# Roots of the norms by power on GpSimd, constants by GpSimd, silu from the exponential, and a new order on every engine, in a fused scan and local attention kernel

### What does this kernel compute?

```python
mod = (silu(c) @ wmod).reshape(32, 6, 1, -1)      # sa, ca, ga, sb, cb, gb
ga = (2 * (ga >= 0) - 1) * maximum(abs(ga), 0.25)  # gb likewise
h = layernorm(x) * (1 + ca) + sa
x = x + ga * scan_block(h)
h = layernorm(x) * (1 + cb) + sb
x = x + gb * attn_ffn(h)

def scan_block(x):
    x_in, z = tanh(x @ W_in[:128].T), sigmoid(x @ W_in[128:].T)
    dt = sigmoid((x_in @ W_x[0]) * W_dt[:, 0] + b_dt)
    a = exp(-softplus(dt))
    y = scan(h = a * h + (1 - a) * x_in)
    return layernorm(y * z) * gamma + beta + x

def attn_ffn(x):                                   # two layers
    h = shift_token(x)
    q, k, v = split(h @ wqkv)                      # 8 heads of 64
    q, k = rotary_xpos(l2norm(q) * qs, l2norm(k) * ks)
    x = x + local_attention(q, k, v, window=64) @ wo
    h = layernorm(shift_token(x)) * lg + lb
    a, g = split(h @ w1 + b1)
    return x + (a * gelu(g)) @ w2 + b2
```

### What does the change do?

Seven parts. GpSimd takes the root of some norms: it adds epsilon and raises to the power -0.5, for two of the four first norms (b_rstd0.2, b_rstd0.3), two of the eight norms within the scan block (b_rstd1.0, b_rstd1.3) and all eight of the feed-forward part (c_root), where the Newton steps and the square are gone; the other roots stay on ScalarE. GpSimd does the memsets, and three of the four gate products b_g. The silu is c / (1 + exp(-c)) in place of the tanh. The halves that the tanh form needed, and the factor -0.5 of the feed-forward input, are gone. The first modulation b_h.0 moves to VectorE, b_h.1 and b_h.2 to ScalarE, and the gate vectors are copied by ScalarE. ScalarE loads tables twelve times. The order of all four lists and the PSUM banks are new; the products of the constant tile ahead of banks are 68 in place of 110.

```diff
 "tensor":
-        mod_mm.0@0+18~0 b_T0.0@1+5~1 outer_mm.0@0 b_x.0@2+1~2 b_z.0@3 b_T0.1@4 b_T0.2@5 gate_mm.0@6+1~6 b_dtmm.0@3
-        b_x.1@0 b_x.2@2 b_z.1@3 b_dtmm.1@0 b_z.2@1 b_dtmm.2@2 b_rows1.0@0 b_cols1.0@0+25~7 b_rows1.1@1 b_rows2.0@0+2~7
-        b_rows1.2@2 b_cols2.0@0+15~7 b_cols1.1@1 b_T0.3@0+7~7 q_proj0.0@3 b_rows2.1@1 b_cols1.2@2 b_x.3@5 q_proj1.0@6
+        mod_mm.0@0+18~0 b_T0.0@0+6~1 outer_mm.0@1 b_x.0@2+6~2 b_z.0@3 b_T0.1@4 b_dtmm.0@2 b_x.1@1 gate_mm.0@5 b_z.1@3
+        b_T0.2@5 b_dtmm.1@1 b_x.2@2 b_rows1.0@1 b_dtmm.2@2+1~6 b_T0.3@3 b_z.2@6 b_x.3@2 b_z.3@0 b_cols1.0@1+1~7
+        b_dtmm.3@0 b_rows1.1@2 b_rows2.0@1 b_cols2.0@1+19~7 b_cols1.1@2 b_rows1.2@5 b1_mm.0@6 b_rows2.1@2 q_proj1.0@0
...
 "scalar":
-        table_sig.0 half_tanh.0 table_exp.0 b_ln0.0 b_rstd0.0 b_h.0 b_ln0.1 b_rstd0.1 b_ln0.2 b_rstd0.2 table_sig.0
-        b_tanh.0 b_gate.0 b_dt.0 b_decay.0 b_tanh.1 b_xs.0 b_tanh.2 b_dt.1 b_decay.1 b_gate.1 b_dt.2 b_gate.2
-        b_decay.2 table_exp.0 b_ln1.0 b_rstd1.0 wq_hi.0 b_ln1.1 b_ln0.3 b_rstd0.3 b_ln2.0 b_rstd2.0 b_rstd1.1 h_hi.0
+        table_exp.0 c_exp.0 b_rstd0.0 b_rstd0.1 table_sig.0 b_tanh.0 b_h.1 b_dt.0 b_gate.0 b_decay.0 mod_raw.0
+        b_tanh.1 b_h.2 b_dt.1 b_gate.1 b_tanh.2 b_decay.1 b_xs.0 b_dt.2 b_decay.2 b_xs.1 b_gate.2 b_tanh.3 b_gate.3
+        wq_hi.0 table_exp.0 b_rstd2.0 b_rstd1.1 b_xs.2 table_sig.0 b_dt.3 h_hi.0 b_decay.3 table_exp.0 b_rstd1.2
...
-        s_exp1.6 kT0.7 qT1.7 kT1.7 v_sb1.7 c_hi.4 pT00.6 c_ln.5 pT01.6 c_rstd.5 c_r2.5 s_exp0.7 oT1.6 s_exp1.7
-        table_gelu.0 c_gelu0.4 c_gelu2.4 c_gelu1.4 table_exp.0 c_ln.6 pT11.7 c_rstd.6 c_r2.6 table_gelu.0 c_gelu0.5
+        v_sb1.7 kT1.7 oT1.5 oT0.5 pT00.6 pT01.6 pT11.6 s_exp0.7 s_exp1.7 pT00.7 pT01.7 pT10.7 table_gelu.0 c_gelu1.4
...
 "gpsimd":
-        b_xh.0 wq_lo.0 b_xh.1 b_xh.2 rot_set.0 b_xh.3 rot_set.1 rot0.0 h_lo.1 qk_clip.0 qk_na.0 qk_nb.0 qk_nc.0
+        consts_set.0 b_rstd0.2 b_rstd0.3 b_g.0 b_rstd1.0 b_xh.0 b_xh.1 b_g.2 wq_lo.0 b_g.3 rot_set.0 b_xh.2 qk_clip.0
+        b_xh.3 h_lo.1 qk_na.0 qk_nb.0 rot0.0 qk_nc.0 k_unit1.0 q_unit1.0 k_unit0.0 b_rstd1.3 qk_clip.1 q_unit0.0
...
+        h_lo.3 qk_na.2 qk_nb.2 qk_nc.2 q_unit1.2 s_norm0.1 q_unit0.2 k_unit1.2 s_norm1.1 rot0.3 qk_clip.3 c_root.0
+        qk_na.3 qk_nb.3 qk_nc.3 q_unit0.3 s_norm0.2 s_norm1.2 rot_set.1 wq_lo.1 c_root.1 h_lo.4 c_root.2 rot1.4
...
 # ScalarE
-                f(ctanh[:], cTs[:], ACT.Tanh, scale=0.5).then_inc(sig["half_tanh"], 1)
+                f(c_e[:], cTs[:], ACT.Exp, scale=-1.0).then_inc(sig["c_exp"], 1)
...
-                f(c_root_row[:, u % SEQS, :], c_mv[:, u % SEQS, :, 1], ACT.Ln, bias=biases[:, 0:1]).then_inc(sig["c_ln"], 1)
-                f(r, r, ACT.Exp, scale=-0.5).then_inc(sig["c_rstd"], 1)
-                f(c_newton_row[:, b, :], c_root_row[:, b, :], ACT.Square).then_inc(sig["c_r2"], 1)
...
 # VectorE
-                v.scalar_tensor_tensor(csilu[:], ctanh[:], 1.0, cTs[:], ALU.add, ALU.mult).then_inc(sig["silu_set"], 1)
+                v.tensor_scalar(c_e[:], c_e[:], 1.0, None, ALU.add).then_inc(sig["silu_set"], 1)
+                v.reciprocal(c_e[:], c_e[:]).then_inc(sig["silu_set"], 1)
+                v.tensor_tensor(csilu[:], c_e[:], cTs[:], ALU.mult).then_inc(sig["silu_set"], 1)
...
-                v.scalar_tensor_tensor(n, c_mv[:, u % SEQS, :, 1], LN_EPS, n, ALU.add, ALU.mult).then_inc(sig["c_newton"], 1)
-                v.scalar_tensor_tensor(n, n, -3.0, c_root_row[:, u % SEQS, :], ALU.add, ALU.mult).then_inc(sig["c_newton"], 1)
...
 # GpSimd
+            def consts(u):
+                g.memset(exponent[:], -0.5)
+                g.memset(ln_eps[:], LN_EPS)
+                g.memset(norm_bias[:], NORM_SHIFT / 2 * LN2)
+                for edge in (0, L):
+                    g.memset(X[:, :, edge:edge + 1], 0.0)
+                for edge in (0, L + 1):
+                    g.memset(oT[:, :, :, edge:edge + 1], 0.0)
+                    g.memset(gel[:, :, :, edge:edge + 1], 0.0)
+                g.memset(gel[:, :, 2, 1:L + 1], 1.0).then_inc(sig["consts_set"], 1)
+            def root(out, variance, eps, name, u):
+                g.tensor_scalar(out, variance, LN_EPS, None, ALU.add).then_inc(sig[eps], 1)
+                pool.wait_ge(sig[eps], u + 1)
+                g.tensor_tensor(out, out, exponent[:].broadcast_to([128, TILES]), ALU.pow).then_inc(sig[name], 1)
+            def c_root(u):
+                pool.wait_ge(sig["c_moments"], 2 * u + 2)
+                root(c_root_row[:, u % SEQS, :], c_mv[:, u % SEQS, :, 1], "c_eps", "c_root", u)
+            def b_gated(u):
+                B = scan_work(u)
+                pool.wait_ge(sig["b_scan"], u + 1)
+                pool.wait_ge(sig["b_gate"], u + 1)
+                g.tensor_tensor(B["gate"], B["gate"], B["decay"], ALU.mult).then_inc(sig["b_g"], 1)
```

More of the change, by code:

```diff
@@ new lines @@
+        b_T0.2@5 b_dtmm.1@1 b_x.2@2 b_rows1.0@1 b_dtmm.2@2+1~6 b_T0.3@3 b_z.2@6 b_x.3@2 b_z.3@0 b_cols1.0@1+1~7
+        b_dtmm.3@0 b_rows1.1@2 b_rows2.0@1 b_cols2.0@1+19~7 b_cols1.1@2 b_rows1.2@5 b1_mm.0@6 b_rows2.1@2 q_proj1.0@0
+        q_proj0.0@6 b_rows1.3@5 v_proj0.0@2 b_cols2.1@4 b_cols1.2@3 b_rows2.2@3 v_proj1.0@2 q_proj0.1@6 v_proj1.1@4
+        q_proj1.1@0 b_cols2.2@3 kT_mm1.0@4 b1_mm.1@2 qT_mm1.0@3 kT_mm0.0@4 s_mm1.0@3 qT_mm0.0@6 s_mm0.0@6+5~7
+        q_proj0.2@0 b_cols1.3@5+12~2 q_proj1.2@2 b_rows2.3@5 qT_mm0.1@4 kT_mm0.1@6 pT_mm11.0@7 pT_mm10.0@4 s_mm0.1@0
@@ new lines @@
+        kT_mm1.1@6 b_cols2.3@5 qT_mm1.1@7 v_proj0.1@4 pT_mm00.0@5 pT_mm01.0@2 oT_mm1.0@7 s_mm1.1@3 q_proj0.3@6
+        v_proj0.2@5 oT_mm0.0@2 q_proj1.3@0 v_proj1.2@5 wo_mm.0@2 kT_mm0.2@6 pT_mm00.1@3 qT_mm1.2@2 qT_mm0.2@4
+        c_rows.0@6 kT_mm1.2@7 pT_mm01.1@2 pT_mm11.1@4 pT_mm10.1@3 s_mm0.2@0 oT_mm0.1@2 oT_mm1.1@7 s_mm1.2@3 c_cols.0@6
+        v_proj0.3@2 v_proj1.3@5 qT_mm0.3@0 wo_mm.1@7 kT_mm0.3@1 c_up2.0@6 kT_mm1.3@5 qT_mm1.3@7 pT_mm01.2@2
+        pT_mm00.2@3 c_up1.0@5 pT_mm10.2@1 pT_mm11.2@3 c_up0.0@6 c_rows.1@5 s_mm0.3@0 s_mm1.3@2 c_down.0@6 oT_mm1.2@7
@@ new lines @@
+        oT_mm0.2@6 c_cols.1@5 q_proj1.4@0 wo_mm.2@6 c_up2.1@5 c_up0.1@7 c_rows.2@6 c_up1.1@4 pT_mm00.3@2 q_proj0.4@0
+        pT_mm01.3@3 v_proj1.4@4 c_cols.2@7 c_down.1@6 c_up0.2@7 c_up1.2@5 c_up2.2@6 q_proj0.5@3 pT_mm10.3@5
+        pT_mm11.3@2 q_proj1.5@0 oT_mm0.3@2 oT_mm1.3@5 c_down.2@6 wo_mm.3@5 kT_mm0.4@3 qT_mm0.4@4 v_proj0.4@2
+        c_rows.3@3 s_mm0.4@4 kT_mm1.4@2 qT_mm1.4@0 v_proj0.5@1 s_mm1.4@6 q_proj0.6@0 c_cols.3@3 v_proj1.5@4 c_up2.3@3
+        c_up0.3@5 c_up1.3@2 q_proj1.6@0 pT_mm01.4@6 qT_mm0.5@4 pT_mm00.4@7 kT_mm1.5@3 kT_mm0.5@5 qT_mm1.5@2 c_down.3@7
@@ new lines @@
+        pT_mm10.4@3 pT_mm11.4@5 s_mm0.5@0 s_mm1.5@4 oT_mm1.4@7 oT_mm0.4@6 q_proj0.7@2 qT_mm1.6@7 wo_mm.4@0 q_proj1.7@6
+        pT_mm00.5@1 pT_mm01.5@4 qT_mm0.6@0 kT_mm0.6@5 v_proj1.6@2 c_rows.4@0 v_proj0.6@4 s_mm0.6@2 kT_mm1.6@4
+        pT_mm11.5@1 pT_mm10.5@6 v_proj0.7@7 s_mm1.6@4 oT_mm0.5@6 oT_mm1.5@1 kT_mm0.7@7 qT_mm0.7@2 v_proj1.7@3
+        qT_mm1.7@7 kT_mm1.7@2 s_mm0.7@4 s_mm1.7@2 pT_mm00.6@6 pT_mm01.6@1 pT_mm11.6@7 c_cols.4@0 pT_mm10.6@6
+        oT_mm0.6@1 oT_mm1.6@6 wo_mm.5@7 wo_mm.6@1 pT_mm00.7@0 c_rows.5@7 c_up0.4@2 pT_mm01.7@1 c_up1.4@0 pT_mm10.7@3
@@ new lines @@
+        pT_mm11.7@1 c_rows.6@4 oT_mm0.7@5 oT_mm1.7@1 c_cols.5@7 c_up2.4@3 wo_mm.7@1 c_cols.6@7 c_up0.5@0 c_rows.7@1
+        c_up1.5@4 c_up1.6@7 c_up0.6@3 c_up2.5@2 c_down.4@4 c_cols.7@2 c_up2.6@1 c_down.5@0 c_up0.7@3 c_up1.7@4
+        c_up2.7@0 c_down.6@1 c_down.7@3""",
+    "scalar": """
+        table_exp.0 c_exp.0 b_rstd0.0 b_rstd0.1 table_sig.0 b_tanh.0 b_h.1 b_dt.0 b_gate.0 b_decay.0 mod_raw.0
+        b_tanh.1 b_h.2 b_dt.1 b_gate.1 b_tanh.2 b_decay.1 b_xs.0 b_dt.2 b_decay.2 b_xs.1 b_gate.2 b_tanh.3 b_gate.3
+        wq_hi.0 table_exp.0 b_rstd2.0 b_rstd1.1 b_xs.2 table_sig.0 b_dt.3 h_hi.0 b_decay.3 table_exp.0 b_rstd1.2
+        b_rstd2.1 qk_sq1.0 qk_sq0.0 b_xs.3 b_hB.1 h_hi.1 qk_ln.0 qk_r.0 v_sb0.0 qk_r2.0 wq_hi.1 qk_sq0.1 b_rstd2.2
+        v_sb1.0 v_sb1.1 qk_sq1.1 b_hB.2 kT1.0 h_hi.2 qT1.0 kT0.0 qk_ln.1 w1_hi.0 qk_r.1 qk_r2.1 qT0.0 s_exp1.0
+        qk_sq0.2 s_exp0.0 qk_sq1.2 qT0.1 kT0.1 b_rstd2.3 w1_hi.1 pT11.0 pT10.0 qk_ln.2 b_hB.3 kT1.1 qT1.1 v_sb0.1
+        qk_r.2 qk_r2.2 pT00.0 oT1.0 s_exp0.1 qk_sq0.3 v_sb0.2 oT0.0 s_exp1.1 qk_sq1.3 kT0.2 qT1.2 qT0.2 pT00.1 v_sb1.2
+        pT11.1 pT01.1 pT10.1 kT1.2 qk_ln.3 qk_r.3 qk_r2.3 oT0.1 s_exp0.2 oT1.1 s_exp1.2 table_gelu.0 c_gelu2.0 kT1.3
+        kT0.3 c_gelu1.0 qT0.3 pT10.2 pT11.2 c_gelu0.0 table_exp.0 s_exp0.3 c_hi.1 oT0.2 qk_sq1.4 s_exp1.3 table_gelu.0
+        c_gelu1.1 c_gelu2.1 c_gelu0.1 pT00.3 v_sb1.4 c_hi.2 qk_sq0.4 h_hi.5 c_gelu0.2 c_gelu1.2 c_gelu2.2 table_exp.0
+        qk_ln.4 qk_sq0.5 pT11.3 qk_r.4 qk_r2.4 pT10.3 qk_sq1.5 oT0.3 oT1.3 qk_ln.5 kT0.4 qT0.4 qk_r.5 qk_r2.5 h_hi.6
+        v_sb0.4 kT1.4 qT1.4 s_exp0.4 qk_sq0.6 s_exp1.4 table_gelu.0 c_gelu2.3 c_gelu1.3 c_gelu0.3 qk_sq1.6 pT00.4
```

(159 more changed lines are left out.)

124 lines of the change are left out of this document (16 added, 108 removed).

### What did one profiled run look like?

One profiled execution on the slowest core, in us unless ns is written; L12 is line 12 of the kernel. 1 busy time (PEld: TensorE's weight loads), 2 busy tenths in 40 slices (PEclk: granted clock), 3 DMA queues, 4 the chain that ended last, 5 costly groups with the idle time before them and its releaser, 6 DMA issues.

```text
span 193.9 us, 5699 instructions; the slowest of 8 cores (192.5 to 193.9 us)
## 1 busy us (share of the span) xinstructions
PE 183.4 (95%) x1978; PEld 145.1 (75%) x1978; DVE 172.1 (89%) x376; ACT 162.3 (84%) x496; POOL 111.9 (58%) x113
## 2 busy tenths in 40 slices
...
## 3 DMA queue, kind: packets, MB, share of 16 engines
...
## 4 chain that ended last, share of the span: by engine, by line
PE 75%; DVE 10%; ACT 6%; issue 4%; DMA 2%; POOL 0%; DVEq 0%; ACTq 0%; POOLq 0%
PE ps L564 8%; PE ps L529 8%; PE ps L520 7%; PE ps L488 7%; PE ps L614 5%; PE ps L466 4%; PE ps L545 4%; PE ps L589 3%; PE ps L468 3%; PE ps L467 3%; PE ps L502 3%; PE ps L590 3%; PE ps L591 3%; PE ps L425 3%; PE ps L549 3%
## 5 line engine op out<-in xcount | busy, mean ns | idle before, releaser
L764 ACT ACTIVATE prob<-ps,nmax 128x128 f32<-128x128 f32 x128 | 45.0, 390 | 1.0 <-DVE nmax L1073 1.0
L1303 POOL TENSOR_TENSOR prob<-prob,lrec 128x1024 f32<-128x1024 f32 x13 | 25.5, 1965 | 18.0 <-DVE lrec L1080 17.9
L1299 POOL TENSOR_TENSOR qk_u<-qk_u,rn 128x512 f32<-128x512 f32 x29 | 30.9, 1091 | 2.7 <-DVE qk_u L1116 1.7
L764 ACT ACTIVATION_READ_ACCUMULATOR prob<-ps,nmax 128x1 f32 x128 | 29.4, 230 | 0.0
L1290 POOL TENSOR_TENSOR qk_u<-qk_u,qk_w 128x1024 f32<-128x1024 f32 x11 | 26.2, 2381 | 3.2 <-DVE qk_w L1109 3.2
L1073 DVE TENSOR_REDUCE nmax<-ps 128x8 f32<-128x1024 f32 x16 | 19.5, 1217 | 1.7 <-PE ps L520 1.6
L1099 DVE TENSOR_TENSOR qk_u<-ps,rot 128x1024 f32<-128x1024 f32 x16 | 19.4, 1212 | 0.8 <-ACT qk_sq L702 0.8
L488 PE MATMUL ps<-idf,qk_u 128*128 128x128 f32 x128 | 19.0, 277 | 0.5 <-ACT V L709 0.4
L1109 DVE TENSOR_TENSOR qk_w<-ps,rot 128x1024 f32<-128x1024 f32 x16 | 19.4, 1212 | 0.0
L1060 DVE TENSOR_REDUCE ss<-qk_sq 128x16 f32<-128x1024 f32 x16 | 19.2, 1202 | 0.0
L702 ACT ACTIVATE qk_sq<-ps 128x1024 f32<-128x1024 f32 x16 | 16.7, 1045 | 2.9 <-PE ps L468 2.8
...
## 6 DMA issues: line engine op xcount, KB each, us to landing
...
w1s<-in_w SPq DMA_DIRECT2D x2, 341.0 KB, 10.5
...
```

The lines of the kernel that those rows point to most:

```text
L764: last = f(prob[:, t, h, :], ps[:, bank_of[f"s_mm{t}", u] + h // 4, o], ACT.Exp, bias=nmax[:, t, h:h + 1], accum_out=lsum[:, t, h:h + 1])
L1299: g.tensor_tensor(x, x, r, ALU.mult).then_inc(sig[f"{'qk'[which]}_unit{t}"], 1)
L1303: g.tensor_tensor(prob[:, t], prob[:, t], lrec[:, t, :].unsqueeze(2).broadcast_to([128, HEADS, 128]), ALU.mult).then_inc(sig[f"s_norm{t}"], 1)
```

### How long did it take before?

| | before |
|---|---|
| time, median of 3 runs | 195.54 us (195.5 to 195.72) |
| the profiled execution: its own time | 195.71 us |
| its span, slowest core (3) | 193.9 us (cores 192.5 to 193.9) |
| granted TensorE clock, by core | 0.995 to 1.000 |
| busy: TensorE | 183.4 us (95%) |
| busy: VectorE | 172.1 us (89%) |
| busy: ScalarE | 162.3 us (84%) |
| busy: GpSimd | 111.9 us (58%) |
| chain that ended last | TensorE 75%, VectorE 10%, ScalarE 6%, issue 4% |

### What was predicted before the run?

TensorE was taken to bound the kernel from 60 us on, VectorE and ScalarE to set the pace before; 3.3 us of a possible 4.9 gave 195.5 - 3.3 = 192.2 us, between 189.5 and 195.4.

### What happened to the run time?

Change in run time: +0.63%.

| | before | after |
|---|---|---|
| time, median | 195.54 us | 197.13 us |
| ratio of the times | | 1.0063, 95% interval 1.0043 to 1.0083 |
| the profiled execution: its own time | 195.71 us | 197.00 us |
| its span, slowest core | 193.9 us | 195.2 us |
| granted TensorE clock, by core | 0.995 to 1.000 | 0.974 to 0.991 |

What follows compares the result with a forecast made beforehand.

Steps and rivals of the forecast that it cites:

- From 60 us on TensorE bounds the kernel, so the table loads, roots and Newton steps saved there are worth nothing: From 60 us on: about 9 us of loads and 8 us of small operations given back, counted as nothing.
- The first tanh comes 0.9 us earlier: Start of the kernel: one root and the modulation leave ScalarE ahead of the first tanh at 10.90 us, about 0.9 us.
- 42 products fewer are up to 4.9 us, if the gaps they filled close, and 3.3 us of them are won: Ahead of 60 us: 42 fewer constant-tile products are 4.9 us if their gaps close; 3.3 us taken as gain.
- VectorE is relieved of 2.5 us: Ahead of 60 us: the memsets and three gate products leave VectorE, about 2.5 us, helping close TensorE's gaps.
- A root on GpSimd takes two operations of 0.43 us or more: GpSimd's roots ahead of 60 us: no faster than the two operations replaced, taking back some 0.5 us.
- The rival that GpSimd's queue makes the feed-forward norm's roots late: Second norm, after 60 us: four of eight roots a microsecond late, start wins 1 us, 198.5 us; chance of slower 0.16.

### Why was the prediction wrong?

The forecast was 192.2 us, a gain of 3.3 us; the change took 197.13 against 195.54 us, a ratio of 1.0063. **The main cause is TensorE's clock.** The change took 42 of 110 products of a constant tile out of TensorE's list. They only filled its waits ahead of 60 us, and most of that waiting stayed. Behind such waits the granted clock fell to half, 1.2 GHz, once or twice before 50 us on each core; the mean over the span went from 0.995 or more to 0.974 to 0.991. With 52 such products put back, and nothing else changed, the clock was full on every core from 20 to 60 us and the kernel took 194.2 us, 0.989 of the time before. With 42 of them taken out of the kernel before, and nothing else changed, it took 1.0143 of its time, at clocks of 0.969 to 0.982.

The spans of the eight cores, split at the start of ScalarE's first tanh, show where time was won and lost. Each row is one profiled execution, and falls are those of the clock before 60 us:

| | first tanh starts | from there to the end | falls on a core |
|---|---|---|---|
| before | 9.7 to 11.3 us | 182.4 to 183.4 us | none |
| changed | 8.6 to 9.5 | 184.1 to 186.3 | one or two |
| changed, 52 products put back | 8.9 to 9.5 | 182.7 to 183.0 | none |
| changed, first waits alone filled | 8.6 to 10.8 | 182.8 to 185.1 | none to two |
| before, 42 products taken out | 9.7 to 10.3 | 184.2 to 186.3 | one or two |

On the slowest cores of before and after, the change began 2.0 us earlier (8.90 for 10.90 us) and then took 3.3 us longer (186.3 for 183.0 us); the spans are 195.2 and 193.9 us.

Point by point:

- *From 60 us on TensorE bounds the kernel, so the table loads, roots and Newton steps saved there are worth nothing.* Right. With the new operations in the old order, the cores that kept their clock ended at 192.3 to 193.8 us, the cores of before at 192.5 to 193.9, though ScalarE did five table loads fewer.
- *The first tanh comes 0.9 us earlier.* It came 2.0 us earlier on the slowest cores (8.90 for 10.90 us). Over eight cores the mean went from 10.57 to 9.13 us. The kernel before with 42 later products taken out, which does the same up to there, came to 9.93 us, so 0.8 to 1.4 us are the change's own, and the size was about right.
- *42 products fewer are up to 4.9 us, if the gaps they filled close, and 3.3 us of them are won.* This is the step that failed. The gaps did not close: VectorE was busy for 9.86 of the 10 us from 30 us on, as before (10.00), and TensorE waited bare, 2.4 us in two waits for one VectorE line and 1.9 us in three for another between 20 and 50 us. Even at full clock, with the 52 products put back, the time behind the first tanh was that of before (182.8 us in the mean of both), so nothing was won there. The products had been read as work that delays, where their worth was that the clock stayed up. The forecast had no term for the clock at all.
- *VectorE is relieved of 2.5 us.* The order gave it other work, and its busy time fell by 1.6 us over the whole span (172.1 to 170.5), and by 0.14 us from 30 to 40 us.
- *A root on GpSimd takes two operations of 0.43 us or more.* It took 0.26 and 0.71 us. The rival that GpSimd's queue makes the feed-forward norm's roots late did not come about: VectorE waited for them 0.8 us in all on the slowest core.

How the half clock costs time: the first projections of 512 columns start 0.43 us apart in it and 0.24 us at full clock, and VectorE behind TensorE runs dry (busy for 3.85 of the 5 us from 45 us on, 5.00 with the 52 products put back). What a fall costs depends on what TensorE has to do in it. Counted from the first tanh, the cores of the kernel before and of the changed order took 182.4 to 183.4 us without a fall; one fall at 31 us, where TensorE mostly waited anyway, made it 183.2 and 183.3 us; one at about 26 us, over the first projections, 184.1 to 184.5 us; two falls 184.6 to 185.1 us; and the slowest core of the changed kernel, at half clock from 25.3 us and for nearly 7 us from 42.4 us, took 186.3 us.

The bare waits themselves cost nothing: with the first waits alone filled, one core kept the full clock, with its later waits bare, and took 182.8 us from the first tanh on, as with all 52 products put back. Another, with the same program, lost the clock twice and took 185.1 us. They ended at 191.9 and 195.9 us; of the 4.0 us between them 2.3 come from the falls and 1.7 from a later first tanh. The time is that of the slowest of eight, so a kernel at this edge pays nearly always: the changed kernel run a second time took 1.0055 of the time before, and with the first waits filled 1.0056, although five of its eight cores ended by 193.1 us in the profiled execution.

This is what the Trainium skill describes in "TensorE: Matmul & The Clock Gate", section "A second HAM failure mode: psum-queue depth-cycling", for a kernel that cycles through PSUM banks: an engine that idles for short whiles between groups of products, often enough, moves between half and full clock and loses throughput. The traces agree: on the slowest core of the changed kernel the longest wait between 20 us and the fall at 25.3 us was 0.83 us, and ahead of the fall at 42.4 us TensorE had waited 1.97 us up to 33.8 us and 0.85 us up to 39.6 us.

What is left of the change at full clock is small. With the 52 products put back it took 194.19 us, between 0.989 (beside runs of the kernel before of 195.4 to 197.1 us) and 0.993 (against 195.54 us), and this gain lies ahead of the first tanh. What stays open: which exact waits tip the clock, and why it falls on some cores and not on others, is not told by these runs.
